# Eight PSUM banks dealt out anew in a cross-attention and mixture-of-experts kernel: six for scores, two for the small outputs

### Which function is being tuned?

```
x = x + attention(layernorm(x), ctx)      # 16 heads of 8, causal mask, padding mask
        Q, K, V = x@wq.T+bq, ctx@wk.T+bk, ctx@wv.T+bv
        probs   = softmax(mask(Q K^T / sqrt(8)))
        out     = (probs V) @ wo.T + bo
h = layernorm(x)
w = top-2 of sigmoid(h@gate + bias), divided by their sum
y = 0.1*(gelu(h@sw_up+sb_up)@sw_down+sb_down) + 0.1*sum_e w_e*(gelu(h@up_e+..)@down_e+..)
x = x + y / (max|y| + 1e-6)
```

### What was edited?

Scores (A and B) get six banks and everything else two. The two outputs of 256 columns and the two of 128 are paired in one bank: wo(t-1) goes to columns 256 to 383 of the bank of tz(t), and tO(t-1) to the same columns of the bank of PV(t). The pair's bank is freed by the reader of the second part: `x1` instead of `norm`, `oTs` instead of `us`. `norm` of a batch now also waits for the product that shares its bank (`m_wo`), and `us` for the transpose that shares its bank (`m_tO`). This holds for batches below 57; from B(57) on, not from the first `up` on, the eight banks are one queue.

```diff
--- before.py
+++ after.py
@@ -281,25 +281,43 @@
            "rank": ("place", 1), "up": ("gelu", 1), "down": ("ye", 1), "t_xT": ("t_xs", 1), "yT": ("yo", 1), "sum": ("fin", 1), "bo": ("bo", 1), "vis": ("vis", 1)}
 
 
+JOINED = {"wo": "tz", "tO": "PV"}
+
+
+def joined(stage, n, i):
+
+    t = GB * n + i + 1
+    return (JOINED[stage], t // GB, t % GB) if stage in JOINED and t < min(LATE_BATCH) else None
+
+
+def has_joined(n, i):
+
+    return 0 < GB * n + i < min(LATE_BATCH)
+
+
 def bank_table(order):
 
 
 
-    scores, others, table = [(i, None) for i in range(5)], [(i, None) for i in range(5, 8)], {}
+    scores, others, table = [(i, None) for i in range(6)], [(i, None) for i in range(6, 8)], {}
     freed_by = {v: k for k, (v, _) in EMPTIES.items()}
-    tiles = False
+    one = False
 
     def pool(stage):
-        return scores if tiles or stage in ("A", "B") else others
+        return scores if one or stage in ("A", "B") else others
 
     for stage, n, i in order:
-        if stage == "up" and not tiles:
-            tiles = True
+        if stage == "B" and GB * n + i == min(LATE_BATCH):
+            one = True
             scores += others
-        if stage in EMPTIES and not (stage == "down" and i):
+        if joined(stage, n, i):
+            table[stage, n, i] = table[joined(stage, n, i)]
+        elif stage in EMPTIES and not (stage == "down" and i):
             table[stage, n, i] = [pool(stage).pop(0) for _ in range(EMPTIES[stage][1])]
         if stage in freed_by:
             by_half = stage in ("max", "exp")
+            if stage in ("norm", "us") and has_joined(n, i):
+                continue
             had = (freed_by[stage], n, i // 2 if by_half else i)
             for g, (b, _) in enumerate(table.get(had, [])):
                 if not by_half or g // 2 == i % 2:
@@ -734,13 +752,16 @@
                 elif stage == "us":
                     t = GB * n + i
                     e.wait_ge(m_PV, t + 1)
+                    if has_joined(n, i):
+                        e.wait_ge(m_tO, t)
                     e.wait_ge(m_tz, max(t - 1, 0))
                     e.activation(u_[t % 2][:, :, :].rearrange("p h q -> p (h q)"), banks[bank_of["PV", n, i][0][0]][:, 0:256], ACT.Identity,
                                  bias=con[:, C_EPS:C_EPS + 1]).then_inc(a_U, 1)
                 elif stage == "oTs":
 
                     t = GB * n + i
-                    bk = banks[bank_of["tO", n, i][0][0]]
+                    at = 256 if joined("tO", n, i) else 0
+                    bk = banks[bank_of["tO", n, i][0][0]][:, at:at + 128]
                     e.wait_ge(m_tO, t + 1)
                     e.wait_ge(a_oT, t)
                     e.activation(oc[:, :], bk[:, 127:128], ACT.Identity, scale=pt_[:, 0:1]).then_inc(a_oc, 1)
@@ -894,6 +915,8 @@
                 elif stage == "norm":
                     z = banks[bank_of["tz", n, i][0][0]][:, 0:256].rearrange("q (g c) -> q g c", g=4)[:, :, 0:4 * HW].rearrange("q g (j d) -> q g j d", d=HW)
                     e.wait_ge(m_tz, t + 1)
+                    if has_joined(n, i):
+                        e.wait_ge(m_wo, t)
                     e.wait_ge(v_on, t)
                     e.reciprocal(rc[:, :, :], z[:, :, :, 8]).then_inc(v_rc, 1)
                     e.wait_ge(v_rc, t + 1)
@@ -901,7 +924,8 @@
                     e.tensor_tensor(on_[t % 2][:, :, :, :], z[:, :, :, 0:8], rc[:, :, :].unsqueeze(3).to_broadcast([128, 4, 4, 8]),
                                     ALU.mult).then_inc(v_on, 1)
                 elif stage == "x1":
-                    bk = banks[bank_of["wo", n, i][0][0]]
+                    at = 256 if joined("wo", n, i) else 0
+                    bk = banks[bank_of["wo", n, i][0][0]][:, at:at + 128]
                     xb = x_[n % NX]
                     e.wait_ge(m_wo, t + 1)
                     e.wait_ge(p_xb, n + 1)
@@ -1370,13 +1394,13 @@
                     e.transpose(z[:, :, 0:32], u_[t % 2][:, 0, :], ident)
                     e.transpose(z[:, :, 3 * HW:3 * HW + 32], u_[t % 2][:, 1, :], ident).then_inc(m_tz, 1)
                 elif stage == "tO":
-                    bk = take(stage, n, i)
+                    bk = banks[bank_of[stage, n, i][0][0]][:, 256:384] if joined(stage, n, i) else take(stage, n, i)[:, 0:128]
                     e.wait_ge(v_on, t + 1)
-                    e.transpose(bk[:, 0:128], on_[t % 2][:, :, :, :].rearrange("q g j d -> q (g j d)"), ident).then_inc(m_tO, 1)
+                    e.transpose(bk, on_[t % 2][:, :, :, :].rearrange("q g j d -> q (g j d)"), ident).then_inc(m_tO, 1)
                 elif stage == "wo":
-                    bk = take(stage, n, i)
+                    bk = banks[bank_of[stage, n, i][0][0]][:, 256:384] if joined(stage, n, i) else take(stage, n, i)[:, 0:128]
                     e.wait_ge(a_oT, t + 1)
-                    e.matmul(bk[:, 0:128], oT_[t % 2][:, :], wo[:, :], start=True, stop=True).then_inc(m_wo, 1)
+                    e.matmul(bk, oT_[t % 2][:, :], wo[:, :], start=True, stop=True, skip_group_check=True).then_inc(m_wo, 1)
                 elif stage == "x2T":
                     bk = take(stage, n, i)
                     p = PORTION_OF[n]
```

### Where does the old version spend its time?

The page is one execution under the profiler, slowest core; times in us unless marked ns, Lnnn a source line. Parts: engine busy times, 40 slices in busy tenths (PEclk is TensorE's granted clock), DMA queues, the critical chain, the costliest instruction groups (busy, mean ns, idle before and its releaser), DMA issues.

```text
span 887.9 us, 21709 instructions
## 1 busy us (share of the span) xinstructions
PE 792.5 (89%) x6977; PEld 536.7 (60%) x6977; DVE 635.1 (72%) x1774; ACT 638.0 (72%) x1185; POOL 539.8 (61%) x634
## 2 busy tenths in 40 slices
PE   5799999989999999999885747999999999967994
PEld 2355555545555555555454536888888888866773
DVE  5756667778687777856664547787777778756897
ACT  3478887877877777876596636988888888858730
POOL 6456665787878788776465743056666565644531
PEclk9899999999999999999898867999999999989998
DMA  4542643352222222211001113667777788773983
GB/s 123 163 141 86 201 127 112 108 164 60 68 72 74 65 74 82 68 59 49 29 20 58 46 69 110 240 218 257 249 246 262 248 293 288 269 227 108 249 232 106
DMA packets 100934, 126.97 MB, mean 143 GB/s; under 512 B 20919, under 2 KB 82039, under 8 KB 94807
## 3 DMA queue, kind: packets, MB, share of 16 engines
q1 hardware_dynamic: 92183, 107.08, 38.3%
q0 software_dynamic: 8640, 18.50, 5.9%
HBM read 77.84 MB, written 39.64 MB: 132 GB/s over the span
## 4 chain that ended last, share of the span: by engine, by line
PE 66%; DVE 9%; ACT 8%; issue 7%; another core or an unknown queue 4%; POOL 3%; SPq 1%; DMA 1%; ACTq 0%; DVEq 0%; POOLq 0%
PE bank L1344 8%; PE bank L1329 6%; ACT prob L760 5%; PE bank L1426 5%; PE bank L1424 5%; PE bank L1435 5%; PE bank L1437 5%; PE bank L1436 5%; PE bank L1425 5%; PE bank L1349 3%; PE bank L1361 3%; PE bank L1322 3%; PE bank L1443 2%; PE bank L1411 2%
## 5 line engine op out<-in xcount | busy, mean ns | idle before, releaser
L760 ACT ACTIVATE prob<-bank,padb,sc 120x512 f32<-120x512 f32 x256 | 178.1, 776 | 80.5 <-PE bank L1349 64.6
L1210 POOL DMA_INDIRECT y_scratch<-yo,ti x142 | 141.1, 993 | 131.2 <-DVE yo L1111 99.2
L1188 POOL TENSOR_SCALAR_AFFINE_SELECT prob<-prob 120x512 f32<-120x512 f32 x256 | 161.7, 635 | 86.2 <-ACT prob L760 80.6
L832 DVE TENSOR_REDUCE nm<-bank 128x4 f32<-128x480 f32 x256 | 150.2, 648 | 66.9 <-PE bank L1329 66.9
L1088 DVE TENSOR_TENSOR gl<-gf,gh 128x512 fp32r<-128x512 f32 (+1 forms) x220 | 144.3, 659 | 59.9 <-ACT gh L808 55.7
L1203 POOL DMA_INDIRECT xs_scratch<-x2r,idx x128 | 127.2, 993 | 49.9 <-issue 33.0
L808 ACT ACTIVATE gh<-gf 128x512 fp32r<-128x512 f32 (+1 forms) x220 | 132.5, 602 | 5.1
L1344 PE MATMUL bank<-qblk,kT 32*120 32x512 f32 x512 | 118.0, 650 | 0.1
L802 ACT ACTIVATE gf<-bank,wt 128x512 f32<-128x512 f32 (+1 forms) x156 | 99.7, 639 | 10.0 <-remote 5.6
L802 ACT ACTIVATE gf<-bank,shb 128x512 f32<-128x512 f32 x64 | 43.5, 679 | 47.0 <-DVE gl L1088 15.9
L1329 PE MATMUL bank<-kblk,qT 32*128 32x480 f32 x512 | 70.5, 616 | 0.7 <-DMA kblk<-kT 0.7
(11 more groups left out here) (202 smaller groups left out, 1653.3 us busy)
## 6 DMA issues: line engine op xcount, KB each, us to landing
wt<-w_scratch SPq DMA_DIRECT2D x39, 1032.0 KB
xt<-xs_scratch SPq DMA_DIRECT2D x32, 280.0 KB
w_scratch<-x2t SPq DMA_DIRECT2D x8, 1024.0 KB
wt<-y_scratch SPq DMA_DIRECT2D x28, 256.0 KB, 4.8
xs_scratch<-padc SPq DMA_DIRECT2D x15, 280.0 KB, 2.9
x<-in_x SPq DMA_DIRECT2D x16, 256.0 KB, 3.0
qblk<-qT SPq DMA_DIRECT2D x64, 64.0 KB
x_scratch<-x SPq DMA_DIRECT2D x16, 256.0 KB, 2.4
```

What stands on the lines that cost most here:

```text
L760: e.activation(prob[u % NP][0:LK, :], banks[bi][0:LK, :], ACT.Exp, scale=sc[0:LK, 0:1], bias=padb[0:LK, t:t + 1]).then_inc(a_ex, 1)
L832: e.tensor_reduce(nm[:, g, i // 2, :], bk[:, 0:480].rearrange("p (j k) -> p j k", j=4), AX.X, ALU.max, negate=True).then_inc(v_mx, 1)
L1188: e.affine_select(out=pv, in_=pv, compare_op=ALU.is_ge, fill=0.0, base=0, pattern=[[0, 4], [1, 128]], channel_multiplier=-1).then_inc(p_cu ...
L1210: e.indirect_dma_start(y_dram, bass.IndirectOffsetOnAxis(ap=ti_[r % NWS][:, c:c + 1], axis=0), yo_[r % NYO][:, c, :], None).then_inc(d_y[r ...
```

### What were the times without the change?

| | |
|---|---|
| Device time, three runs | 857.03, 857.86, 858.45 us; median 857.86 us |
| The profiled execution, first to last instruction (its span) | 887.9 us |
| The profiled execution's own time without the profiler | not given; the span is the only time of it |
| PE busy | 792.5 us, 89% of the span |
| ACT, DVE, POOL busy | 638.0, 635.1, 539.8 us |
| Granted TensorE clock, mean | 0.961 of full |
| Attention (first A to last B) | 14.9 to 457 us of the span |

### What happened to the run time?

The edit saved 0.70% of the run time.

The changed kernel takes 852.43 us (median of four runs, 849.50 to 853.33) against 857.67 us before: a ratio of 0.9930, 95% interval 0.9907 to 0.9954. A second measurement gave 851.22 us over twelve runs against 857.29, ratio 0.9944 (0.9925 to 0.9964). So it is faster by 5 to 6 us, half of the 11.2 forecast, and both intervals exclude no change. The profiled execution spans 851.6 us.

What follows compares the result with a forecast made beforehand. The loop of B, exp, A and max was taken as bound by the five score banks. Savings of 8.9 us in twelve groups, 1.2 in batches 1 to 7 and 1.1 at the end sum to 11.2: 857.9 to 846.7 us, range 835 to 861.

Steps and rivals of the forecast that it cites:

- What bounds the loop: Attention's steady state: B, exp, bank free, A, max, bank free, B, set by the five score banks; six remove waits.
- First to second, 6.24: From a four-batch group's first B to its second: 6.24 us against 6.37, saving 0.13, with tz behind oTs.
- Second to third, 6.3: From a group's second B to its third: PE bound, about 6.3 us, saving 0.45 that B sheds.
- Third to fourth, 5.75: From a group's third B to its fourth: ACT's loop through oTs gives 5.75 us against 5.98, saving 0.23.
- Fourth to first, with the choice: Fourth B to next group's first, top-2 choice on DVE: q waits for oTs; third to first saves 0.09 in all.
- Fourth to first, the other groups: Same step without the choice: DVE waits for POOL's `rstd`, so nothing is taken beyond the third step's 0.23 us.
- Batches 1 to 7, 1.2 us: Head of the attention: saving at a similar rate of 0.74/4 us a step, 1.2 us in all.
- The end, 1.1: Last batches: B(56) and the one after it shed 0.57 us each, 1.1 together.
- the one queue, 0±2: Single queue of eight banks from B(57) on: put at nothing, bounded by plus and minus 2 us.
- The stalls come back in full: Rival: freed waits count fully in two of four steps, 2.5 us a group, 30 us; 828 us; chance 0.12.
- x1 and POOL take over: Rival: PV can't pass x1 and `rstd` is awaited, leaving 2 to 4 us gain; 854 us; chance 0.15.
- Slower, q and tz behind oTs: Rival: exp starts no earlier, fourth step costs 0.48 us more, first 0.06; 7 us loss, 865 us; chance 0.15.

Runs made afterwards that it cites:

- `nm` ahead: Changed kernel with DVE doing the cast and `nm` before `nb`, which waits for `rstd`: 843.46 us, ratio 0.9857; same edit on the kernel before: 854.42 us.
- the second profile of the change: Changed kernel profiled again with no edit: span 849.5 us.
- the switch alone: Kernel before, five and three banks, with only the one queue of eight banks moved to start at B(57): 857.94 us, ratio 1.0009.
- the experiment with q: Changed kernel with `nm` ahead of `nb`, and q taking the second bank of the small queue so it does not wait for oTs: 843.72 us, ratio 0.9831.
- the second profile of before: Kernel before profiled again with no edit: device time 858.73 us, span 857.0 us.
- the statistics a step later: Kernel with `nm` ahead and q's bank dealt by group, input layer-norm statistics, `rstd` and `nb` moved behind the load of `x`: 856.51 us, ratio 0.9982.

### Why was the prediction right or wrong?

- **What bounds the loop: right.** B, exp, bank, A, max, bank was the loop. The sixth bank took out both waits; with five banks and joined outputs the usual steps were the old ones.
- **First to second, 6.24: right** (6.29). oTs sets it.
- **Second to third, 6.3: right** (6.24). The usual step saves 0.42, forecast 0.45. PV does wait for x1, eleven times, 0.2 us each, and it decides nothing, as said.
- **Third to fourth, 5.75: right** (5.80), with tz waiting for oTs (0.50 at 289.09).
- **Fourth to first, with the choice: the wait right, the size a little off.** q waits 0.71 us for oTs, as forecast. The step is 7.85, listed as 7.9; but 0.09 saved in two steps, of which the third saves 0.23, is a fourth of 8.11, and the 7.9 was counted from the old start of B. From exp to the next B are 297.52 - 292.19 = 5.33 us, as worked out; the rest came from exp, 2.51 behind its B and not 303.23 - 300.11 = 3.12. One premise was wrong: `max` was said to start no earlier, but it starts 0.07 us behind that B, where it was 0.13, with the B itself 0.2 earlier.
- **Fourth to first, the other groups: the step that failed.** It said that DVE waits for POOL's `rstd` there and took nothing beyond 0.23. The usual step is 6.75, 0.14 better than that. But I looked only at when `rstd` comes, and not at what POOL does behind it: the masks of the batch, which an earlier exp brings forward. "Nothing is added on POOL" was true of instructions and false of their place. Its price: with `nm` ahead the fourth steps sum to 86.1 after and, by the same usual steps (6.89, 7.98, one 8.76, the last 6.28), to 88.3 before. Against these the change alone has 14.5 us too much and the kernel before 4.5: 10.0 us lost. That is an estimate; 1.6 of the 4.5 lie in the two steps where only the clock fell, so that the held operations may have cost up to 11.6. The timed runs gave back 6 to 8, since the version with `nm` ahead loses elsewhere. In one step the pause itself is 1.2 us (7.97 against 6.75), and the fallen clock 1.65 more (9.62 against 7.97). The first profile of before had such a step, 9.87 us behind group 6, with nearly the same durations (1.18, 0.71, 0.62, from 192.97 us on) and a wait of `nmT` of 2.28; the prediction says nothing of it.
- **Batches 1 to 7, 1.2 us: mis-sized.** B(8) starts 5.6 us earlier (87.9 to 82.3). 3.5 of it lie in the seven steps from B(1) on (45.6 to 42.1 us, four of them 5.80 after), the rest ahead of B(1). I had scaled the average of the steady state instead of asking which of its steps applies to the head, where the group's later stages are not yet there.
- **The end, 1.1, and the one queue, 0±2: right.** B(56) to B(63) shortened by 1.0, the rest grew by 0.5 (in the second profile of the change it shrank by 0.8), and the switch alone gave 1.0009.
- **The sum.** Over the twelve groups the first three steps gained 0.5 + 4.9 + 1.8 = 7.2 us by their sums, the fourth 88.3 - 86.1 = 2.2 without the pauses: 9.4, forecast 8.9. With 5.6 in the head and 0.5 at the end that is 15.5; less 10.0 for the held operations, 5.5; the two profiles differ by 5.4 (all parts are cut from these two, so their sum fits by arithmetic and proves no cause). So two errors of opposite sign, +4.4 in the head and -10.0, lie behind a forecast of 846.7 that is 5.7 us under the measured time. That they partly cancel is luck; without the one in the head the time would have been some 857. It is within the range, and the chance of a gain was rightly the largest.
- **The rivals.** "The stalls come back in full": no; no step of the steady state fell under 5.77. "x1 and POOL take over" gave 854, the nearest figure, and for the wrong reason: x1 decides nothing, and POOL costs time not by a wait for `rstd` but by its masks, beside which DVE's operations are held. "Slower, q and tz behind oTs": its price exists (0.87 us in a step, by the experiment with q), but exp's earlier start covers it, as the forecast had it: the usual step is 0.13 to 0.14 shorter even so.
- **What would show it**: exp at 1.37, the steps, tz and q at oTs came as listed. B's remaining twelve waits for the maximum are short in sum, 4.6 us. "exp's waiting little changed (some 40 us)": 57.0 after, 58.7 in the second profile of before; the 44.5 of the earlier trace rows came from the first. Of the signs of being wrong, steps under 5.6 are found ahead of B(2) alone (5.06 and 5.46), PV waits for x1 in 11 places, and no wait of us for tO shows.

### What carries over to other kernels?

When a stall goes, look not only at what waits next but at which engines now run side by side that did not before: here GpSimd's masks moved 0.4 us forward, onto three short VectorE operations, and took back some 10 of 15.5 us. The sign in a profile is a small operation whose mean duration changes between two kernels (274 to 701 ns for `nb`) while its shape does not; put the one that TensorE needs ahead of the one that waits for GpSimd. And where two banks are dealt to many readers in turn, ask for each taker which reader it inherits: the same other bank for q gained 0.87 us in one half of the groups and lost 0.63 in the other.

### What did the runs show of the hardware that was not expected?

- A held VectorE operation can last over several GpSimd operations in a row, not only over the one in progress: 1.18 us over two masks of 0.6 (265.93), 2.42 over the rest of an addition and three masks (262.81 with the statistics a step later), and 4.86 over the rest of an addition, two more and three masks (172.04 in that trace), for 128 x 4 elements that take 0.16 to 0.17 otherwise.
- Around a pause of TensorE of 2.27 to 2.77 us the granted clock fell to 0.50 for some 3.4 us in four of five places with the change (and once more behind one of 1.66), and those steps took 8.8 to 9.6 us where the one without a fall took 7.97. Which places those are differed between two executions of one kernel. In the second profile of before it also fell at 136 and 248.5 us, with PE booked as busy for the 4 us before but only 9 to 17 matmuls in each 2 us of them.
- One profiled execution of the kernel before held some 30 us of pauses that the second one lacked, as did, by their times, the timed runs.
